# One transformer layer with a stencil step: context products of attention in two batches of eight heads, a ring of nine transposes, new slots for the stages

### What does this kernel compute?

```python
# B, S, D, H, HD, F = 32, 256, 256, 16, 16, 1024; all float32
emb = silu(sin_emb(timestep)) @ W_ada + b_ada
scale, shift = split(emb[:, None, :], 2)
x = ln(src) * (1.0 + scale) + shift
q, k, v = (x @ Wq + bq), (x @ Wk + bk), (x @ Wv + bv)     # each to (B, H, S, HD)
scores = einsum('bhqd,bhkd->bhqk', q / sqrt(HD), k) + attention_bias   # bias (B, H, S, S)
scores = where(src_mask, -inf, scores)
probs = softmax(scores)
ctx = einsum('bhqk,bhkd->bhqd', probs, v)                 # to (B, S, D)
x = x + (ctx @ Wo + bo)
h = ln(x) * g2 + beta2
x = x + gelu2(h @ W1 + b1) @ W2 + b2                      # gelu2(x) = x * sigmoid(1.702 x)
# then, on each (S, D) plane x of the 32 as a grid, with central differences inside
# and one-sided ones at the edges:
df = -(grad(A0 * x, rows) + grad(A1 * x, columns)) + 0.5 * (grad2(B0 * x, rows)
     + grad2(B1 * x, columns) + grad(grad(B2 * x, columns), rows) + grad(grad(B2 * x, rows), columns))
out = maximum(x + df * dt[:, None, None], 0.0)
```

### What was edited?

The context product now takes eight heads at a time, as two bursts an item: heads 0 to 7 in slot 21, heads 8 to 15 in slot 5 of the next item. No matmul is added or left out, and the accumulation over two heads in one bank is the same. The ring of evacuated transposes has nine places instead of eight, numbered through all items, and the waits on it follow. Many slots in the tables of all five queues are different; the division of the evacuations between ScalarE and VectorE is the same.

```diff
@@ -30,7 +30,7 @@
 NG = H // GROUP
 ROWS = 64
 PARTS = 3
-P_RING, PT_RING = 4, 8
+P_RING, PT_RING = 4, 9
 EPS = 1e-5
 NEG = -2.0 ** 127
 HUGE = 3.4e38
@@ -40,16 +40,16 @@
 
 
 
-AT_SP = {"src": 23, "mask": 7, "scatter": [10, 31], "bias": [11, 24, 6, 7], "store": 20}
-AT_POOL = {"power1": 0, "mask": 18, "power2": 15, "x2b": 28, "one_plus_tanh": [20, 24, 26, 27],
-           "g low": [25, 27, 30, 30], "u low": 12, "products": 11, "u1": 12, "u2": 5, "sides": 18, "side_sum": 18,
+AT_SP = {"src": 22, "mask": 0, "scatter": [10, 31], "bias": [11, 24, 6, 7], "store": 20}
+AT_POOL = {"power1": 4, "mask": 14, "power2": 15, "x2b": 30, "one_plus_tanh": [21, 24, 26, 27],
+           "g low": [25, 27, 29, 31], "u low": 13, "products": 11, "u1": 12, "u2": 5, "sides": 16, "side_sum": 19,
            "centre_sum": 20}
-AT_PE = {"x.T": 13, "qk": [18, 28], "v": 8, "rec.T": 3, "rec spread": 6, "wo": 11, "h.T": 16,
-         "ffn1": [18, 19, 22, 26], "ffn2": [28, 33, 33, 35], "stencil": 14}
-AT_ACT = {"x.T": 12, "qk": [15, 28], "rec.T": 0, "rec spread": 5, "h.T": 13, "x": 1, "h": 13,
-          "tanh": [17, 19, 22, 25], "gelu high": [20, 22, 25, 28], "relu": 25}
-AT_DVE = {"norm1": 1, "x split": 13, "qk split": [19, 30], "v": 7, "rec": 0, "context": 6, "x2": 12, "h split": 15,
-          "gelu": [21, 23, 24, 26], "u high": 10, "edges": 5, "edge sums": 8, "z": 25, "x3": 35}
+AT_PE = {"x.T": 11, "qk": [18, 28], "v": 8, "rec.T": 5, "rec spread": 6, "wo": 12, "h.T": 17,
+         "ffn1": [18, 19, 22, 26], "ffn2": [29, 34, 34, 36], "stencil": 16}
+AT_ACT = {"x.T": 11, "qk": [15, 27], "rec.T": 4, "rec spread": 5, "h.T": 14, "x": 2, "h": 13,
+          "tanh": [18, 19, 22, 25], "gelu high": [20, 22, 25, 29], "relu": 25}
+AT_DVE = {"norm1": 1, "x split": 13, "qk split": [19, 30], "v": 9, "rec": 1, "context": 6, "x2": 12, "h split": 15,
+          "gelu": [21, 23, 24, 26], "u high": 10, "edges": 6, "edge sums": 8, "z": 25, "x3": 35}
 PT_ON_ACT = [0, 1, 2, 4, 5, 8, 9, 10, 11, 13, 14]
 
 
@@ -567,23 +567,21 @@
                                                    Pb[:, n % P_RING, t, k * P:(k + 1) * P], ident[:])
                 last.then_inc(s_T, 1)
 
-            def context(i, par, gr):
+            def context(i, c):
 
                 for on_act in (True, False):
-                    sem_, value = evacuated(on_act, i, GROUP * gr + GROUP - 1)
-                    if not (value == 0):
-                        pe.wait_ge(sem_, value)
-                if gr == 0:
+                    pe.wait_ge(*evacuated(on_act, i, 8 * c + 7))
+                if c == 0:
                     pe.wait_ge(s_vev, i + 1)
                     if not (i == 0):
                         pe.wait_ge(s_cn, i)
-                c, e = gr // 2, gr % 2
-                for k in range(NT):
-                    for q in range(GROUP):
-                        n = gr * GROUP + q
-                        last = mm(pC_[32 * q:32 * q + 32, c, :], V[:, k, head_of(n), :],
-                                  PT[:, n % PT_RING, k, :], start=(e == 0 and k == 0),
-                                  stop=(e == 1 and k == NT - 1))
+                for e in range(2):
+                    for k in range(NT):
+                        for q in range(GROUP):
+                            n = 8 * c + 4 * e + q
+                            last = mm(pC_[32 * q:32 * q + 32, c, :], V[:, k, head_of(n), :],
+                                      PT[:, (i * H + n) % PT_RING, k, :], start=(e == 0 and k == 0),
+                                      stop=(e == 1 and k == NT - 1))
                 last.then_inc(s_ctx, 1)
 
             def prologue():
@@ -627,11 +625,10 @@
                             transposed_probs(i, n - 2)
                         if n < 2 and post:
                             transposed_probs(b, n - 2 + H)
-                        gr = n // GROUP - 1
-                        if n % GROUP == 2 and gr >= 0 and att:
-                            context(i, par, gr)
-                        if n % GROUP == 2 and gr < 0 and post:
-                            context(b, 1 - par, NG - 1)
+                        if n == 10 and att:
+                            context(i, 0)
+                        if n == 2 and post:
+                            context(b, 1)
                     if zero and h == 5:
                         folded_bias()
                     if nxt and h == AT_PE["x.T"]:
@@ -751,7 +748,7 @@
                 for c in range(NC):
                     last = mm(M1[:, c, :], sel[:, c, :], recT[:], start=True, stop=True)
                 last.then_inc(s_rT, 1)
-                context(L, L % 2, NG - 1)
+                context(L, 1)
                 pe.wait_ge(s_cn, L + 1)
                 for t in range(NT):
...
@@ -862,12 +859,12 @@
 
             def probs_evac(i, n):
                 act.wait_ge(s_T, i * H + n + 1)
-                if i == 0 and 4 <= n < PT_RING:
+                if i == 0 and 4 <= n < 8:
                     act.wait_ge(s_b1mm, 1)
                     act.wait_ge(s_w1, NC)
-                if not (i == 0 and n < PT_RING):
-                    act.wait_ge(s_ctx, i * NG + n // GROUP - 1)
-                act.activation(PT[:, n % PT_RING], pT[n % 2][:], ACT.Copy).then_inc(s_ptA, 1)
+                if i * H + n >= PT_RING:
+                    act.wait_ge(s_ctx, (i * H + n - PT_RING) // 8 + 1)
+                act.activation(PT[:, (i * H + n) % PT_RING], pT[n % 2][:], ACT.Copy).then_inc(s_ptA, 1)
 
             def prologue():
                 act.wait_ge(s_cst, 1)
@@ -1041,12 +1038,12 @@
 
             def probs_evac(i, n):
                 dve.wait_ge(s_T, i * H + n + 1)
-                if i == 0 and 4 <= n < PT_RING:
+                if i == 0 and 4 <= n < 8:
                     dve.wait_ge(s_b1mm, 1)
                     dve.wait_ge(s_w1, NC)
-                if not (i == 0 and n < PT_RING):
-                    dve.wait_ge(s_ctx, i * NG + n // GROUP - 1)
-                dve.tensor_copy(PT[:, n % PT_RING], pT[n % 2][:]).then_inc(s_ptD, 1)
+                if i * H + n >= PT_RING:
+                    dve.wait_ge(s_ctx, (i * H + n - PT_RING) // 8 + 1)
+                dve.tensor_copy(PT[:, (i * H + n) % PT_RING], pT[n % 2][:]).then_inc(s_ptD, 1)
 
             def prologue():
 
@@ -1186,7 +1183,7 @@
                         if zero:
                             dve.wait_ge(s_zero, 3)
                         if not zero:
-                            dve.wait_ge(s_ctx, i * NG)
+                            dve.wait_ge(s_ctx, i * NC)
 
                         for t in range(NT):
                             for e in range(2):
@@ -1302,7 +1299,7 @@
                 dve.tensor_tensor(rec[:, :, 1], recf[:], rec[:, :, 0].bitcast(F32), ALU.subtract).then_inc(s_rec, 1)
                 if H - 1 not in PT_ON_ACT:
                     probs_evac(L, H - 1)
-                dve.wait_ge(s_ctx, (L + 1) * NG)
+                dve.wait_ge(s_ctx, (L + 1) * NC)
                 dve.wait_ge(s_rTs, L + 1)
                 dve.wait_ge(s_x2b, L * 2)
                 dve.wait_ge(s_hn, L * 2)
```

### What does the profiler show before the change?

The page is one execution under the profiler, slowest core; times in us unless marked ns, Lnnn a source line. Parts: engine busy times, 40 slices in busy tenths (PEclk is TensorE's granted clock), DMA queues, the critical chain, the costliest instruction groups (busy, mean ns, idle before and its releaser), DMA issues.

```text
span 1385.8 us, 34682 instructions
## 1 busy us (share of the span) xinstructions
PE 1315.1 (95%) x11184; PEld 1165.7 (84%) x11184; DVE 1089.7 (79%) x3799; ACT 1087.3 (78%) x3250; POOL 856.8 (62%) x981
## 2 busy tenths in 40 slices
PE   3879999999999999999999999999999999999986
PEld 3768888888888888888888888888888888888875
DVE  5578778888877778887888887788888778888758
ACT  2768888877888877888887788888778888778863
POOL 1206667666666766666776666676666667666653
PEclk8889999999999999999999999999999999999997
DMA  7765554465555456555446565545656554555510
GB/s 189 185 150 160 166 161 141 142 167 150 185 153 166 139 144 169 157 176 151 145 140 167 151 182 154 169 131 153 168 153 186 151 157 128 164 165 163 164 51 16
DMA packets 231108, 211.69 MB, mean 153 GB/s; under 512 B 29552, under 2 KB 230416, under 8 KB 230928
## 3 DMA queue, kind: packets, MB, share of 16 engines
q1 hardware_dynamic: 230448, 209.08, 52.9%
q10 hardware_dynamic: 480, 0.39, 0.2%
HBM read 150.68 MB, written 8.39 MB: 115 GB/s over the span
## 4 chain that ended last, share of the span: by engine, by line
PE 38%; DVE 22%; POOL 17%; issue 12%; ACT 9%; DMA 1%; ACTq 0%; SPq 0%; POOLq 0%; DVEq 0%
PE M L523 20%; POOL g_hl L453 8%; PE pT L566 6%; DVE bias L1165 6%; PE pS L554 3%; POOL x2b L446 3%; PE pS L556 3%; ACT Pb L898 3%; POOL th L450 3%; PE pCtx L584 2%; DVE qk L1040 2%; ACT th L939 2%; POOL rs L402 2%; DVE th L1227 2%; ACT xn L817 2%
## 5 line engine op out<-in xcount | busy, mean ns | idle before, releaser
L898 ACT ACTIVATE Pb<-bias,nmax 128x256 f32<-128x256 f32 x1024 | 510.8, 503 | 116.6 <-DVE nmax L1165 116.0
L1165 DVE CUSTOM_DVE_ANT_0 bias<-pS,bias 128x256 f32<-128x256 f32 x1024 | 389.7, 418 | 84.4 <-PE pS L556 76.8
L566 PE MATMUL pT<-ident,Pb 128*128 128x128 f32 x2048 | 309.9, 274 | 8.7 <-ACT PT L870 4.0
L556 PE MATMUL pS<-Ks,Qs 128*128 128x256 f32 x1024 | 304.1, 379 | 0.0
L566 PEld LDWEIGHTS pT<-ident,Pb 128*128 128x128 f32 x2048 | 237.4, 141 | 11.3 <-ACT Pb L898 6.1
L556 PEld LDWEIGHTS pS<-Ks,Qs 128*128 128x128 f32 x1024 | 198.8, 194 | 17.5
L554 PE MATMUL pS<-mneg,ident_b 128*128 128x512 bf16 x512 | 197.9, 387 | 9.8 <-DMA Ks<-qk 7.8
L870 ACT ACTIVATE PT<-pT 128x512 f32<-128x512 f32 x352 | 205.5, 584 | 0.0
L523 PE MATMUL M<-w_hl,g_hl 128*128 128x256 f32 x1488 | 195.5, 283 | 10.4 <-POOL g_hl L453 10.4
L523 PE MATMUL M<-hT,w_hl 128*128 128x256 f32 x1512 | 201.5, 283 | 2.5 <-DVE hT L1330 1.9
L898 ACT ACTIVATION_READ_ACCUMULATOR Pb<-bias,nmax 128x1 f32 x1024 | 196.2, 192 | 0.0
(11 more groups left out here) (222 smaller groups left out, 2362.6 us busy)
## 6 DMA issues: line engine op xcount, KB each, us to landing
bias<-fside SPq DMA_DIRECT2D x256, 512.0 KB, 4.9
Qs<-qk SPq DMA_DIRECT2D x381, 64.0 KB, 2.8
Ks<-qk SPq DMA_DIRECT2D x381, 64.0 KB, 2.8
src<-x SPq DMA_DIRECT2D x32, 256.0 KB, 5.4
out<-u SPq DMA_DIRECT2D x31, 256.0 KB, 5.2
mask_w<-mask SPq DMA_DIRECT2D x32, 64.0 KB, 4.6
PT<-W SPq DMA_DIRECT2D x1, 1024.0 KB, 8.9
grids<-B_grid SPq DMA_DIRECT2D x3, 256.0 KB, 5.8
```

The source lines that it names most:

```text
L556: last = mm(pS[n % 2][:, t, :], Qs[:, hd // 2, t * P:(t + 1) * P], Ks[:, hd, :], start=False, stop=(t == NT - 1))
L566: last = nc.tensor.transpose(pT[n % 2][:, k, t * P:(t + 1) * P], Pb[:, n % P_RING, t, k * P:(k + 1) * P], ident[:])
L898: act.activation(Pb[:, n % P_RING, t], bias[:, n // GROUP % 2, n % GROUP, t], ACT.Exp, scale=-1.0, bias=nmax[:, n, t:t + 1], accum_out=sum ...
L1165: dve.tensor_tensor_reduce(out=bias[:, n // GROUP % 2, n % GROUP, t], in0=pS[n % 2][:, t], in1=bias[:, n // GROUP % 2, n % GROUP, t], scal ...
```

### How long did it take before?

| | |
|---|---|
| median of 3 runs | 1388.26 us (1388.15 to 1390.4) |
| profiled execution, its own time | 1387.62 us |
| its span | 1385.8 us |
| mean granted TensorE clock | 0.984 |
| TensorE matmul (PE) busy | 1315.1 us, 95% |
| VectorE (DVE) busy | 1089.7 us, 79% |
| ScalarE (ACT) busy | 1087.3 us, 78% |
| GpSimd (POOL) busy | 856.8 us, 62% |
| context matmuls (L584) | 137.6 us summed over x2048 |

### What was predicted before the run?

The prediction took the kernel to be bound by TensorE's program order, busy for 95% of the span. 1388.3 - 10.6 (starts saved) + 3.5 (slots) gave about 1381 us, range 1368 to 1398 us.

### Faster or slower?

Slower: a run takes 3.8% more time than it did.

The changed kernel takes 1440.5 us (median of 4 runs, 1436.13 to 1444.26) against 1388.2 us; the ratio is 1.0385, 95% interval 1.0366 to 1.0404. It is slower by 52 us, or 1.7 us for each of 31 item periods.

The account below looks back on a forecast made before the run.

Parts of the forecast that it names:

- TensorE is busy for 95%, so what is taken from it comes off the end: TensorE's program order, 400 to 1200 us: waits only about 0.6 us of each item's 40.8, so savings shorten the run.
- two starts fewer save 0.165 us each: Context bursts on TensorE: two of four starts an item go, over 32 items 64 x 0.165 = 10.6 us saved.
- the ring of nine adds no wait: Ring of evacuated transposes: head 9's evacuation needs the first burst, already issued ahead of that head's transposes; nothing charged.
- the slots add 3 to 4 us: Moved slots: waits at the second feed-forward product and ahead of h.T can move either way; 3 to 4 us charged.
- The strongest way to the other side: Waits at second feed-forward product and h.T grow 0.7 and 0.3 us an item, 32 us; about 1405 us, half gives 1394.

### Why was the prediction wrong?

The forecast was 1381 us (1368 to 1398), faster; the measured time is 1440.5 us against 1388.2.

**The main cause.** The time is set by a chain of stages through four engines that closes once an item (x3, the stencil's u, the second norm, h.T, the feed-forward, the next x3), and merging the context bursts moved TensorE work into places of this chain where it costs the most. Every engine works in program order, so a burst delays whatever stands behind it in TensorE's queue. A burst of eight heads takes 1.86 us where one of four takes 1.00. In slot 21 it stands between h.T and the later quarters of the feed-forward's first product, in slot 5 between the product that ends in x3 and the scores for which VectorE waits before it casts u for the stencil. With the new slot tables kept throughout, the four ways of arranging the bursts measured, as ratios to the kernel before:

| | second batch split (slots 29, 5) | second batch whole (slot 5) |
|---|---|---|
| first batch split (slots 13, 21) | 1.0090 (1400.2 us) | 1.0188 (1410.0 us) |
| first batch whole (slot 21) | 1.0331 (1432.4 us) | 1.0385 (1440.5 us) |

The whole first burst costs 2.0 to 2.4%, the whole second one 0.5 to 1.0%, both together 2.95%, which is 41 of the 52 us. The redrawn tables by themselves, with four bursts and the ring of eight, cost the other 0.9%. By the traces, an item's 1.26 us between the first and the last corner of the table are 1.33 - 0.39 us from x3 over the low half of u to the normed rows (slot 5), 0.86 us from h.T to the second feed-forward product for slot 21 less 0.72 us for slot 29, and 0.19 us from there to x3.

**Step: TensorE is busy for 95%, so what is taken from it comes off the end.** This step failed. The waits of 0.6 us an item were read as a small loss on top of a TensorE bound. Beside these runs they look like the sign that the chain and TensorE's work were level, so that a change had to be costed on the chain too. When a copy of 16 context matmuls (0.90 us) was put into slot 21 of the changed kernel, in which TensorE idles 2.5 us an item, the period rose by 0.89 us and both waits stayed. When the first batch was split again, which gives TensorE one more start, the kernel fell from 1440.5 to 1410.0 us.

**Step: two starts fewer save 0.165 us each.** The mechanism was there: the idle time ahead of a burst was 0.167 us, and an item's context cost TensorE 4.05 us instead of 4.66. So summed, the saving on the context looks even larger than forecast, but outside its two waits TensorE's item shrank by 0.1 us only (40.23 to 40.13). The start itself was priced too high: in the kernel before, four transposes ahead of a burst take 0.53 us to the next start (717.33 to 717.86) and 0.44 us elsewhere (720.76 to 721.20), which makes 0.09 us a start and not 0.165. And the places matter more than the sum. Slots 21 and 5 each grew by 0.86 us. What left slot 13 gave nothing back: with a burst of four there again, x3 to the low half of u and from there to the normed rows stayed at 9.41 and 5.26 us, against 9.39 and 5.25. What left slot 29 gave back 0.72 us an item, less than the whole burst in slot 5 cost.

**Step: the ring of nine adds no wait.** This held. ScalarE's evacuations stood idle for 1.0 us in the whole run, and for their transposes.

**Step: the slots add 3 to 4 us.** This term was mis-sized by more than ten times. The wait for the last gelu product went from 0.35 to 1.21 us an item and the wait for the normed rows ahead of h.T from 0.24 to 1.26 us, together 1.9 us an item or some 60 us. The strongest way to the other side was named with just these two waits, but it was sized by how much earlier TensorE would arrive (0.7 and 0.3 us; its sum, 1388.3 + 32 - 10.6, is 1410 us and not the 1405 us given), as if the other engines' results came at fixed times. They came later, because the same bursts delayed what they are made from: the whole burst in slot 21 alone put 0.86 us between h.T and the second feed-forward product (20.47 to 21.33 us). The waits themselves are largely the room that the vacated slots left. With heads 0 to 3 put back into slot 13 the one for the normed rows was 0.11 us, and the kernel was 30 us faster. And the second burst's 1.86 us in slot 5 was not costed at all: its victim is VectorE, which waited for the scores behind it. In the changed kernel and in the one with the new tables and four bursts (VectorE, timelines):

```profile
723.04 0.42 DVE L1162 CUSTOM_DVE_ANT_0 bias<-pS,bias 128x256 f32<-128x256 f32 x1 [1.64 <-PE pS L556]
...
724.86 1.19 DVE L1242 TENSOR_TENSOR ed<-x,edge 128x8 f32<-128x8 f32 x4
```

```profile
738.99 0.42 DVE L1165 CUSTOM_DVE_ANT_0 bias<-pS,bias 128x256 f32<-128x256 f32 x1 [0.78 <-PE pS L556]
...
741.15 0.49 DVE L1245 TENSOR_TENSOR ed<-x,edge 128x8 f32<-128x8 f32 x4
```

The wait for the scores is 1.64 against 0.78 us, the burst's 0.86 us once more, and the four small edge products behind it then take 1.19 instead of 0.49 us and the edge sums 0.12 us longer. VectorE got 0.35 us back at a later wait, and x3 to the low half of u grew from 8.06 to 9.39 us.

**What the tables did.** On the old tables the two bursts took 1495.5 us, so the new ones took half of the harm back, some 30 us of it because the clock did not fall there. With four bursts they are 0.9% slower than the old ones, 0.52 us an item. So what the batching costs (107 us on the old tables, 41 on the new) and what the tables cost depend on each other. Of the 0.52 us the trace puts 0.96 between the low half of u and the normed rows and 0.53 between h.T and the second feed-forward product; 0.54 and 0.43 us are won on the rest. The 0.53 us go with TensorE's wait of 0.92 us for head 11's evacuation ahead of the burst in slot 29, in place of 0.35 us for the last gelu product; the changed kernel has no burst there and not that wait. In the 0.96 us one looks first at GpSimd's mask (0.62 us), which now stands ahead of the norm's power. But behind it GpSimd still waits for VectorE's statistics (new tables, four bursts):

```profile
747.39 0.62 POOL L392 TENSOR_SCALAR mneg<-mask_w 128x512 bf16<-128x512 uint8 x1
748.45 0.28 POOL L399 TENSOR_SCALAR ve<-mv 128x2 f32<-128x2 f32 x1 [0.44 <-DVE mv L1017]
748.81 0.65 POOL L400 TENSOR_SCALAR nm<-mv 128x2 f32<-128x2 f32 x1
```

So half of it is statistics that come later (3.04 to 3.54 us from the low half of u to the power), and the other half (1.64 to 2.10 us from there to the normed rows) is all but GpSimd's nm of two elements, at 0.65 instead of 0.19 us. No run moved one slot alone, so this split of the 12 us is read from the traces and not shown by a run. Nor was it tried whether the kernel before has any slack in the chain at all. There GpSimd waits 0.52 us for the statistics too, so VectorE's queue, and not the stencil's products, was the last strand of the chain at that place.

### What carries over to other kernels?

In a software pipeline look for the chain that carries one item's result into the next item's work, and cost a change by what it puts into that chain and what it takes out, not by the busiest engine's total; two short, regular waits of a 95% busy engine can already be its sign. Merging small bursts into a large one saves starts, but everything behind it in the same queue waits for the whole burst, so a burst belongs where nothing of the chain stands behind it. If a tuned schedule must be redrawn to bear a change, time the new schedule without the change as well: here it was 0.9% slower by itself, and the change 2.95% on top.

### What did the runs show of the hardware?

**TensorE's clock fell to half behind waits of 1.9 us.** On the old tables with two bursts TensorE idled 1.87 to 1.89 us an item ahead of the second feed-forward product. In 21 of 30 items the granted clock then fell to 0.50, and the 24 matmuls took 4.62 us instead of 3.09; in nine, behind the same wait, it stayed at 1.00. With waits of 1.2 to 1.3 us there (the changed kernel) it stayed at 1.00 from 100 to 1376 us. No run changed this wait alone. The page "TensorE: Matmul & The Clock Gate" of the Trainium skill, Part 1, says that a gate passes half or all of the clock's pulses, by how busy the array has lately been; the two levels of these rows agree with it.

**Small VectorE and GpSimd operations stretched beside each other's.** Four edge products on 8 elements a partition took 2.11 us in the kernel before, 1.19 in the changed one and 0.49 with the new tables alone. One of them takes 0.15 us by itself; in the kernel before they stood beside GpSimd's products of x3 with the grids, and single ones took up to 1.26 us. In the changed kernel the first of the four took 0.96 us, until GpSimd's addition to u ended, and the other three 0.15 us each. With the new tables alone they began 0.2 us before the end of one of GpSimd's products, and the first took 0.26 us. The other way round, GpSimd's nm of two elements took 0.65 us in the changed kernel, and ended as VectorE's subtraction for xT did:

```profile
732.85 0.69 DVE L1027 TENSOR_TENSOR xT<-xTf,xT 128x512 fp32r<-128x512 f32 x1
```

```profile
732.94 0.65 POOL L400 TENSOR_SCALAR nm<-mv 128x2 f32<-128x2 f32 x1
```

In the kernel before it took 0.19 us, and that subtraction started only behind it:

```profile
749.13 0.19 POOL L400 TENSOR_SCALAR nm<-mv 128x2 f32<-128x2 f32 x1
```

```profile
749.66 0.69 DVE L1030 TENSOR_TENSOR xT<-xTf,xT 128x512 fp32r<-128x512 f32 x1
```

The page "SBUF — State Buffer" of the Trainium skill, under "Who interferes with whom", says that VectorE and GpSimd share one pair of ports, which one operation holds exclusively; the stretched durations agree with it, though no run here moved just one of the two.
